# Handing three quarters of a small row copy from ScalarE to GpSimd, freeing a PSUM bank at once, and turning the first expert rows one head earlier

## The chip, the cores and the metric

The kernel runs on one core of a Trainium2 chip. The metric is the device time of one execution in microseconds. The engines are named as in the profile: PE is TensorE, with its weight loads shown as PEld; ACT is ScalarE, DVE is VectorE, POOL is GpSimd, SP is SyncE, which here only issues DMAs.

## The reference, cut to what matters

Two layers work on x of 4 batches, 256 queries, 128 features. The second layer is what the change touches: a 16-head cross attention with 512 keys per batch, then a mixture of experts with the single best of 8 experts for each token.

```python
# layer 1, attention: 16 heads of 8 features, an integer mask over keys
scores = jnp.einsum('bhsd,bhtd->bhst', qh, kh) / math.sqrt(D_K)
scores = jnp.where(mask == 0, jnp.float32(-1000000000.0), scores)
attn = jax.nn.softmax(scores, axis=-1)
out = jnp.einsum('bhst,bhtd->bhsd', attn, vh)
# layer 1, experts: one expert per token
routing_indices = jnp.argmax(router_logits, axis=-1)
for e in range(E):
    g, u = xe @ gate_w[e].T, xe @ up_w[e].T
    out = out + where(mask, (silu(g) * u) @ down_w[e].T, 0.0)
```

## The kernel before, in words

Layer 0 comes first and is not touched. Then the second attention runs in 16 **units** (`UNITS`), four heads (`GH`) of one batch each, and each unit in four steps (u, j), one head per step. Every engine has its own instruction stream, written out by hand in the same order of (u, j); engines meet only at semaphores. Small jobs of other batches (norms, projections, routing) are hung beside these steps by the table `BESIDE1`: at (7, 3), for example, `("lg", 0)` is the routing logits of batch 0.

One head's life: PE forms the scores by query (`scores_q`, L1249) six heads ahead (`LEAD`), DVE takes their masked row maxima (`maximum`, L1000) and, when four heads are complete, splits the negated maxima of the unit into two bf16 parts. PE turns these into 8 rows (`turn_max`, L1347) in PSUM bank "M", at step j = 2 of the unit before. ACT then copies the 8 rows into the query operand `qst`, once for each of the four heads (`minus_max_rows`, L713). Those 8 rows, together with a constant selector in the key operand, add minus the maximum inside the scores matmul. PE forms the scores by key (`scores_k`): L1317 writes the mask for j = 0 and 1, ACT's `set_bias` (L739) writes it for j = 2 and 3, and L1322 accumulates the products. ACT exponentiates (`exps`, L729), and PE multiplies by the values (`weigh`, L1336) in bank "A" during steps 0 and 1 of the next unit. ACT copies the result out (`copy_out`, L720), PE turns it back by token (`turn_out`, L1114) in bank M at step 3, and DVE normalises it.

Banks A and M are used by many jobs in turn. `claim` makes PE wait until the job before has been emptied, `copied` makes an engine wait for the same event. So the order in which jobs hold a bank is fixed. In steps 2 and 3, bank M goes from the maxima's rows to `turn_out`: PE's `turn_out` waits until ACT has copied the rows. Bank A goes from the logits `lg` to `weigh` of the next unit; for batches 0 to 2 the logits are emptied by DVE's `one_hot` (L924, L926), one step after PE has written them and behind that step's maxima and the normalisation.

When a batch's tokens are routed, DVE computes each token's place, and POOL scatters the rows into bins in DRAM (`scatter`, L582). After the third batch's queue, the tables of experts are made (`tabA`, `tabB` at (14, 2)), SP starts the weights of the first steps, and POOL gathers the rows of the first expert steps (`rows_in`, L590). POOL's stream before the change holds no step loop for this stage: its jobs stand one behind another, each waiting for its input.

The experts run as 16 pipelined steps after the units. PE turns the gathered rows (L1409), ACT copies them (L771), PE forms gate and up (L1402, L1403), ACT and DVE form the activation (L766, L1087, L1092), PE turns it (L1418) and multiplies by the down weights (L1429, L1430), DVE adds the residual (L1099) and POOL scatters the result (L616). Steps -2 and -1 of the pipeline fill it: they stand between the last unit's exponentials and its `weigh`. The remaining jobs of batch 3 hang beside the expert steps by `BESIDE2`.

## Time and profile before

| what | value |
|---|---|
| median of 3 runs | 303.01 us (302.84 to 304.63) |
| the profiled execution's own time | 306.6 us |
| its span | 304.8 us |
| granted PE clock, mean over the span | 0.943 |
| PE busy | 251.7 us, 83% |
| DVE busy | 187.6 us, 62% |
| ACT busy | 174.1 us, 57% |
| POOL busy | 92.3 us, 30% |

The units run from about 86.5 us to 234 us of the span, the expert steps from there to the end. Busy shares are averages over stages. Matmuls are pipelined and their ends are modelled, so PE's busy time says that it had work in hand, not that it ran at its peak.

### The profile page before, as it was taken

How to read it: one execution, taken by the hardware profiler on the slowest of the kernel's cores; microseconds unless marked ns; L12 is line 12 of the kernel's file. 1: busy time of each engine (PE TensorE's matmuls, PEld its weight loads, DVE VectorE, ACT ScalarE, POOL GpSimd, SP SyncE). 2: the span in 40 equal slices, each digit the busy share in tenths (PEclk: the TensorE clock that was granted, in tenths of full speed). 3: DMA queues.
4: the chain of work that ended last, by engine and by line, in shares of the span. 5: the costliest groups of instructions: out<-in, count | busy, mean ns of one | idle time of the engine just before them, and what ended most of it. 6: DMA issues, size and time to landing. Idle time of an engine off the chain costs nothing.

```text
span 304.8 us, 5698 instructions
## 1 busy us (share of the span) xinstructions
PE 251.7 (83%) x1920; PEld 130.2 (43%) x1920; DVE 187.6 (62%) x659; ACT 174.1 (57%) x305; POOL 92.3 (30%) x108
## 2 busy tenths in 40 slices
PE   0799998696788899999998898798977499687991
PEld 0345666465343454444443343334433255344551
DVE  3190956849989768797787677746851157323440
ACT  1167464433057897888887878848777143313340
POOL 2543692604303300021201130001353303565533
PEclk9999999879799999999999999959979989779997
DMA  6990456241373899400029995201046812666500
GB/s 183 395 402 6 109 150 150 72 135 37 99 171 100 166 297 298 137 28 2 0 68 303 425 341 142 73 1 37 0 157 201 330 15 87 212 211 186 174 19 7
DMA packets 21451, 45.15 MB, mean 148 GB/s; under 512 B 1798, under 2 KB 16525, under 8 KB 20464
## 3 DMA queue, kind: packets, MB, share of 16 engines
q1 hardware_dynamic: 9936, 31.11, 32.4%
q10 hardware_dynamic: 9824, 10.00, 11.7%
q0 software_dynamic: 1664, 3.69, 3.5%
q8 instruction: 16, 0.26, 0.4%
q14 instruction: 11, 0.09, 0.1%
HBM read 30.85 MB, written 13.93 MB: 147 GB/s over the span
## 4 chain that ended last, share of the span: by engine, by line
PE 35%; ACT 15%; DVE 9%; issue 7%; another core or an unknown queue 4%; POOL 1%; POOLq 0%; DVEq 0%; ACTq 0%
ACT p_region L729 8%; PE banks L1336 7%; PE banks L1322 6%; PE banks L1249 5%; PE banks L1402 5%; DVE scores_unused L1000 4%; ACT q_region L713 3%; PE banks L1317 3%; PE banks L1429 3%; PE banks L1114 2%; ACT ctx_region L720 1%; PE banks L1418 1%; ACT banks L739 1%; DVE q_region L1087 1%
## 5 line engine op out<-in xcount | busy, mean ns | idle before, releaser
L1000 DVE CUSTOM_DVE_ANT_0 scores_unused<-banks,mask_bias 128x512 bf16<-128x512 f32 x128 | 82.6, 688 | 22.6 <-PE banks L1249 22.0
L729 ACT ACTIVATE p_region<-banks 128x1024 f32<-128x1024 f32 x64 | 65.1, 1018 | 28.6 <-PE banks L1322 28.3
L500 POOL TENSOR_TENSOR ln_rstd<-ln_var_eps,minus_half 128x2 f32<-128x2 f32 x16 | 12.2, 765 | 120.8 <-DVE ln_var_eps L809 120.8
L1249 PE MATMUL banks<-k_region,q_region 80*128 80x512 bf16 x128 | 41.9, 397 | 4.0 <-DVE max L1000 3.3
L1322 PE MATMUL banks<-q_region,k_region 80*128 80x256 bf16 x256 | 39.9, 280 | 0.7 <-ACT banks L739 0.7
L1336 PE MATMUL banks<-p_region,values 128*9 128x256 f32 x512 | 35.4, 398 | 2.3 <-DVE mask_bias L926 2.3
L739 ACT ACTIVATE banks<-mask_bias_by_key 128x1024 f32<-128x1024 bf16 x32 | 32.9, 1028 | 1.5
L1322 PEld LDWEIGHTS banks<-q_region,k_region 80*128 80x128 bf16 x256 | 22.6, 99 | 16.3 <-issue 9.6
L1402 PE MATMUL banks<-k_region,q_region 128*64 x64 | 24.6, 512 | 3.6 <-issue 2.7
L766 ACT ACTIVATE q_region<-banks 128x352 f32<-128x352 f32 x16 | 7.4, 464 | 34.1 <-PE banks L1403 25.6
L1403 PE MATMUL banks<-k_region,q_region 128*64 128x352 f32 x64 | 24.7, 513 | 0.0
L582 POOL DMA_INDIRECT binned_dram<-token_rows,mask_bias x8 | 8.2, 1024 | 50.4 <-issue 50.4
L616 POOL DMA_INDIRECT out_dram<-q_region x16 | 16.0, 998 | 19.5 <-DVE q_region L1099 16.3
L1249 PEld LDWEIGHTS banks<-k_region,q_region 80*128 80x128 bf16 x128 | 10.9, 100 | 21.1 <-DVE max L1000 11.0
L1087 DVE SCALAR_TENSOR_TENSOR q_region<-q_region,banks 128x352 f32<-128x352 f32 x16 | 8.3, 520 | 17.9 <-ACT q_region L766 12.2
L1429 PE MATMUL banks<-k_region,q_region 128*64 (+1 forms) x96 | 14.6, 290 | 4.8 <-DVE q_region L1099 4.8
L1114 PE MATMUL banks<-constants,token_rows 128*128 128x128 f32 x32 | 7.1, 307 | 13.8 <-DVE token_rows L815 12.1
L1336 PEld LDWEIGHTS banks<-p_region,values 128*9 128x9 f32 x512 | 11.2, 91 | 16.9 <-issue 7.4
L590 POOL DMA_INDIRECT q_region<-binned_dram,mask_bias x16 | 15.6, 975 | 8.6 <-issue 4.7
L1114 PE MATMUL banks<-constants,ctx_region 128*128 128x128 f32 x40 | 8.9, 305 | 9.3 <-ACT q_region L713 5.5
L713 ACT ACTIVATE q_region<-banks 8x1024 bf16<-8x1024 bf16 x16 | 16.0, 998 | 0.7 <-PE banks L1347 0.7
L1430 PE MATMUL banks<-k_region,q_region 128*64 128x128 f32 (+1 forms) x96 | 14.6, 290 | 0.0
(147 smaller groups left out, 451.4 us busy)
## 6 DMA issues: line engine op xcount, KB each, us to landing
binned_dram<-ctx_region ACTq DMA_DIRECT2D x2, 4626.0 KB, 25.9
k_region<-experts_dram SPq DMA_DIRECT2D x17, 544.0 KB, 4.1
k_region<-k_parts_dram SPq DMA_DIRECT2D x4, 1152.0 KB
k_region<-experts_dram SPq DMA_DIRECT2D x1, 3808.0 KB, 19.8
q_region<-q_parts_dram SPq DMA_DIRECT2D x12, 192.0 KB
k_region<-mask1k_dram SPq DMA_DIRECT2D x1, 2048.0 KB, 11.9
k_region<-mask_dram SPq DMA_DIRECT2D x1, 2048.0 KB, 16.0
k_parts_dram<-q_region SPq DMA_DIRECT2D x4, 384.0 KB, 2.6
```

The source lines that it names most:

```text
L616: g.indirect_dma_start(out_d, bass.IndirectOffsetOnAxis(ap=gin[:, s - 1, 2 * D:ROW].bitcast(U32), axis=0), yo[:, (s - 1) % YBUFS, :], None ...
L713: emptied(a.activation(dst, src.unsqueeze(1).broadcast_to([MROWS, GH, SQ]), ACT.Copy), f"X{u}")
L729: a.activation(pt[:, u % 2, j, :, :].rearrange("p (c t) q -> p c (t q)", c=2), ps[:, c:c + 2, :], ACT.Exp, scale=float(D1) ** -0.5).then_i ...
L739: a.activation(ps[:, c:c + 2, :], m1kb[:, b, 2:6, :].rearrange("p (c t) q -> p c (t q)", c=2), ACT.Copy).then_inc(bias_set, 1)
L1000: return v.tensor_tensor_reduce(out=junk[:, q, :], in0=scores, in1=m1b[:, QT * (u // 4) + q, :], scale=1.0, scalar=-3e38, op0=ALU.add, op1 ...
L1114: last = m.transpose(bank(job)[:, t * P:(t + 1) * P], src(t), ident)
L1249: return m.matmul(out, qst[0:R, (u * GH + j) * SQ + q * P:(u * GH + j) * SQ + (q + 1) * P], kst[0:R, (u * GH + j) * SK:(u * GH + j + 1) * ...
L1322: last = m.matmul(ps[:, first + c, t * SQ:(t + 1) * SQ], kst[0:R, k:k + P], qst[0:R, (u * GH + j) * SQ:(u * GH + j + 1) * SQ], start=False ...
L1336: last = m.matmul(half(f"W{u}")[32 * j:32 * j + VW, :], v1[:, b * KT + t, u % 4 * GH + j, :], pt[:, u % 2, j, t, :], start=t == 0, stop=t ...
L1402: m.matmul(ps[0:HALF, 4 + k - 2 * nxt, 0:I], ginT[:, nxt, 0:HALF], first, start=True, stop=True)
L1403: last = m.matmul(ps[HALF:P, 4 + k - 2 * nxt, 0:I], ginT[:, nxt, HALF:P], second, start=True, stop=True)
L1429: m.matmul(ps[0:HALF, 6, 0:P], hT[0:rows, nxt, c - HALF:c], first[0:rows], start=n == 0, stop=n == 2)
```

## The change

It has five parts.

1. ACT copies the 8 rows of negative maxima only to the unit's first head (8x256 in place of 8x1024). POOL copies that block in SBUF to the other three heads (8x768), and PE waits for POOL's copy ahead of the unit's second head. POOL's stream of this stage is now written out by (u, j), so that its other jobs stand between these copies: at j = 2 the copy for the next unit comes first, then the jobs of that step.
2. For batches 0 to 2 DVE copies the logits out of bank A in the step in which PE writes them; `one_hot` reads the copy.
3. Step -2 of the expert pipeline (turn and copy the first gathered rows) is moved from behind the last unit's exponentials to behind its third head, step (15, 2). It turns into PSUM bank 4 in place of bank 0.
4. In an expert step PE's jobs of `BESIDE2` at (s, 0) stand between the gate and the up matmuls; before, they stood behind the turning of the rows.
5. Function definitions move ahead of the loops that now call them.

```diff
+ROWS_TURNED_AT = (15, 2)
 # POOL
-            inverse_root("s2", 3)
-            inverse_root("s3", 2)
-            output_bias(2)
-            inverse_root("s3", 3)
-            output_bias(3)
...
+            def max_rows_to_heads(u):
+                copied(pool, f"X{u}")
+                first = u * GH * SQ
+                src = qst[0:MROWS, first:first + SQ].unsqueeze(1).broadcast_to([MROWS, GH - 1, SQ])
+                dst = qst[0:MROWS, first + SQ:first + GH * SQ].rearrange("p (j q) -> p j q", j=GH - 1)
+                g.tensor_copy(dst, src).then_inc(max_rows, 1)
...
             pool.wait_ge(ids_set, 1)
-            for b in PHASE_BATCHES[0]:
-                inverse_root("s4", b)
-                scatter(b)
...
+            max_rows_to_heads(0)
+            for u in range(UNITS):
+                for j in range(GH):
+                    if j == 2 and u + 1 < UNITS:
+                        max_rows_to_heads(u + 1)
+                    for kind, b in BESIDE1.get((u, j), []):
+                        beside(kind, b)
 # ACT
-                dst = qst[0:MROWS, u * GH * SQ:(u + 1) * GH * SQ].rearrange("p (j q) -> p j q", j=GH)
-                emptied(a.activation(dst, src.unsqueeze(1).broadcast_to([MROWS, GH, SQ]), ACT.Copy), f"X{u}")
+                emptied(a.activation(qst[0:MROWS, u * GH * SQ:u * GH * SQ + SQ], src, ACT.Copy), f"X{u}")
...
+                    if (u, j) == ROWS_TURNED_AT:
+                        pipeline(step, -2, -1)
-            pipeline(step, -2, 0)
+            pipeline(step, -1, 0)
             copy_out(UNITS - 1)
 # DVE
+                if kind == "lg" and b < B - 1:
+                    arrived(dve, job)
+                    emptied(v.tensor_copy(te(0, b), bank(job)[:, 0:QT * E].rearrange("p (t e) -> p t e", e=E)), job)
+                    copied(dve, job)
 # PE
+                if j == 1:
+                    pe.wait_ge(max_rows, u + 1)
...
+                        if k == 0:
+                            for kind, b in BESIDE2.get((s, 0), []):
+                                beside(kind, b)
...
-                    m.transpose(ps[:, 0, 0:P], gin[:, s + 2, 0:D], ident)\
+                    m.transpose(ps[:, 0 if s + 2 else 4, 0:P], gin[:, s + 2, 0:D], ident)\
...
+                    if (u, j) == ROWS_TURNED_AT:
+                        pipeline(step, -2, -1)
             pe.wait_ge(moe_w_in, 32)
             pe.wait_ge(exp1, UNITS * GH - 1)
-            pipeline(step, -2, 0)
+            pipeline(step, -1, 0)
```

## Rows read from the trace of the kernel before

**Rows 1.** The page: busy time of each engine over the whole span.
```profile
PE 251.7 (83%) x1920; PEld 130.2 (43%) x1920; DVE 187.6 (62%) x659; ACT 174.1 (57%) x305; POOL 92.3 (30%) x108
```

**Rows 2.** Stretches of a unit: length, busy PE, PEld, DVE, ACT, POOL; PEclk, DMA share, GB/s.
```profile
158.40:167.20 8.80, 7.35 (x72) 3.21 (x72) 6.45 (x33) 5.94 (x7) 0.72 (x1) 1.00 0.96 285
167.20:175.90 8.70, 7.85 (x74) 3.67 (x72) 5.43 (x20) 7.38 (x10) 1.47 (x2) 1.00 1.06 418
193.20:206.30 13.10, 11.45 (x86) 4.50 (x84) 7.80 (x36) 7.50 (x11) 1.09 (x1) 0.74 0.15 43
```

**Rows 3.** Waits within the units: waiter, releaser, us in total, times, longest.
```profile
PE banks L1114 <- ACT q_region L713: 5.5, 11, 0.9
PE banks L1249 <- DVE max L1000: 3.3, 12, 0.8
PE banks L1336 <- DVE mask_bias L926: 2.3, 2, 1.2
PE banks L1317 <- ACT q_region L713: 0.6, 1, 0.6
```

**Rows 4.** Timeline of one unit's turn: start, us, instruction, idle before and releaser.
```profile
167.22 1.00 ACT L713 ACTIVATE q_region<-banks 8x1024 bf16<-8x1024 bf16 x1
168.13 1.00 ACT L729 ACTIVATE p_region<-banks 128x1024 f32<-128x1024 f32 x1
168.27 0.44 PE L1114 MATMUL banks<-constants,ctx_region 128*128 128x128 f32 x2 [0.59 <-ACT q_region L713]
171.81 0.61 PE L1322 MATMUL banks<-q_region,k_region 80*128 80x256 bf16 x4
```

**Rows 5.** Line L720, ACT's copy of 256 columns: min/median/max in ns.
```profile
L720 ACT ACTIVATE ctx_region<-banks x16: 364/366/384, 102.3 to 241.2; 128x256 f32<-128x256 f32 x16
```

**Rows 6.** Groups of POOL instructions: busy us, mean ns, idle before.
```profile
L512 POOL TENSOR_SCALAR mask_bias<-q_region 128x512 bf16<-128x512 uint8 x6 | 12.1, 2012 | 0.5
L520 POOL CAST q_region<-q_region 128x512 bf16<-128x512 f32 x4 | 2.4, 611 | 6.3 <-ACT q_region L652 6.3
```

**Rows 7.** Timeline: DVE's operations alone and beside POOL's.
```profile
52.54 0.61 DVE L815 TENSOR_SCALAR token_rows<-token_rows,ln_mean_var,ln_rstd 128x128 f32<-128x128 f32 x2
56.00 1.60 DVE L815 TENSOR_SCALAR token_rows<-token_rows,ln_mean_var,ln_rstd 128x128 f32<-128x128 f32 x2
...
56.36 1.16 POOL L522 TENSOR_TENSOR q_region<-q_region 128x512 f32<-128x512 f32 x1
...
181.05 0.69 DVE L1000 CUSTOM_DVE_ANT_0 scores_unused<-banks,mask_bias 128x512 bf16<-128x512 f32 x1
181.16 1.58 POOL L505 TENSOR_SCALAR token_rows<-token_rows,ln_mean_var,ln_rstd 128x128 f32<-128x128 f32 x2
```

**Rows 8.** Timeline of unit 8 around the logits' bank.
```profile
159.70 0.61 PE L1322 MATMUL banks<-q_region,k_region 80*128 80x256 bf16 x4
...
161.05 0.36 DVE L926 SCALAR_TENSOR_TENSOR mask_bias<-banks,mask_bias,constants 128x8 f32<-128x8 f32 x2
...
161.47 1.05 PE L1336 MATMUL banks<-p_region,values 128*9 128x256 f32 x16 [1.16 <-DVE mask_bias L926]
```

**Rows 9.** A half microsecond of unit 12, columns as in rows 2.
```profile
198.50:199.00 0.50, 0.50 (x9) 0.02 (x2) 0.00 (x0) 0.14 (x1) 0.00 (x0) 0.50 0.00 0
```

**Rows 10.** Timeline from the last unit to the experts.
```profile
223.79 1.09 POOL L590 DMA_INDIRECT q_region<-binned_dram,mask_bias  x1 [3.64 <-DVE mask_bias L982]
224.79 0.44 PE L1114 MATMUL banks<-constants,ctx_region 128*128 128x128 f32 x2 [0.92 <-ACT q_region L713]
230.99 0.60 PE L1322 MATMUL banks<-q_region,k_region 80*128 80x256 bf16 x4
234.54 0.51 PE L1402 MATMUL banks<-k_region,q_region 128*64 x1 [0.82 <-ACT q_region L771]
241.25 0.38 ACT L720 ACTIVATE ctx_region<-banks 128x256 f32<-128x256 f32 x1 [4.63 <-remote]
```

**Rows 11.** Line L590, the gathers of expert rows: from issue to landing.
```profile
DMA to landing us min/median/max: 2.8/4.8/6.3
```

**Rows 12.** Timeline of expert step 2 on DVE: the last batch's logits.
```profile
252.72 0.17 DVE L924 TENSOR_REDUCE mask_bias<-banks 128x2 f32<-128x16 f32 x1 [1.52 <-PE banks L1215]
```

More of the change, by code:

```diff
@@ L323, in build @@
         sq_ready, sq_used = sem("score_q_ready"), sem("score_q_used")
[L324 removed]
+        negmax1, max_rows = sem("negmax1"), sem("max_rows")
         st_ready, exp1 = sem("score_k_ready"), sem("exp1")
@@ L739, in set_bias, with step @@
                 a.activation(ps[:, c:c + 2, :], m1kb[:, b, 2:6, :].rearrange("p (c t) q -> p c (t q)", c=2), ACT.Copy).then_inc(bias_set, 1)
+            def step(s, par, there):
+                nxt = par ^ 1
+                if there(s + 1):
+                    act.wait_ge(gu_ready, s + 2)
+                    if s >= 1:
+                        act.wait_ge(h_done, s)
+                    a.activation(eg[:, nxt, :], ps[:, 4 - 2 * nxt, 0:I], ACT.Tanh, scale=0.5).then_inc(eg_done, 1)
+                if there(s + 2):
+                    act.wait_ge(gT_ready, s + 3)
+                    if s >= 0:
+                        act.wait_ge(gu_ready, s + 1)
+                    a.activation(ginT[:, par, :], ps[:, 0 if s + 2 else 4, 0:P], ACT.Copy).then_inc(gT_copied, 1)
+                for kind, b in BESIDE2.get((s, 0), []):
+                    beside(kind, b)
+                if there(s):
+                    act.wait_ge(hT_ready, s + 1)
+                    if s >= 2:
+                        act.wait_ge(y_ready, s - 1)
+                    for n, (c, rows) in enumerate(ITILES):
+                        last = a.activation(hT[0:rows, par, n * P:(n + 1) * P], ps[0:rows, 1, n * P:(n + 1) * P], ACT.Copy,
+                                            scale=0.5)
+                    last.then_inc(hT_copied, 1)
+                for kind, b in BESIDE2.get((s, 1), []) + BESIDE2.get((s, 2), []):
+                    beside(kind, b)
             minus_max_rows(0)
@@ L926, in one_hot @@
                     ins = v.scalar_tensor_tensor(rank[:, t, :], lgv[:, t, :], mxl[:, t:t + 1], C("rank8")[:, 0:E], ALU.is_equal, ALU.mult)
-                emptied(ins, f"lg{b}")
-                copied(dve, f"lg{b}")
+                if direct:
+                    emptied(ins, f"lg{b}")
+                    copied(dve, f"lg{b}")
+                else:
+                    chain(ins)
                 for t in range(QT):
@@ L1403, in step @@
                         last = m.matmul(ps[HALF:P, 4 + k - 2 * nxt, 0:I], ginT[:, nxt, HALF:P], second, start=True, stop=True)
+                        if k == 0:
+                            for kind, b in BESIDE2.get((s, 0), []):
+                                beside(kind, b)
                     last.then_inc(gu_ready, 1)
@@ L1433, in step @@
                     beside(kind, b)
+            turn_max(0)
+            for u in range(UNITS):
+                for j in range(GH):
+                    if GH * u + j + LEAD < GH * UNITS:
+                        scores_q(GH * u + j + LEAD)
+                    scores_k(u, j)
+                    if j == 0 and u >= 1:
+                        weigh(u - 1, 0)
+                    if j == 1 and u >= 1:
+                        weigh(u - 1, 1)
+                    if j == 2 and u + 1 < UNITS:
+                        turn_max(u + 1)
+                    if j == 3 and u >= 1:
+                        turn_out(u - 1)
+                    for kind, b in BESIDE1.get((u, j), []):
+                        beside(kind, b)
+                    if (u, j) == ROWS_TURNED_AT:
+                        pipeline(step, -2, -1)
+            pe.wait_ge(moe_w_in, 32)
             pe.wait_ge(exp1, UNITS * GH - 1)
-            pipeline(step, -2, 0)
+            pipeline(step, -1, 0)
             weigh(UNITS - 1, 0)
```

70 lines of the change are left out of this document (18 added, 52 removed).

## The prediction, made before the result was known

> **What bounds the kernel now.** I read the page's busy times first, then the stretches of single units, then the waits within the units, and only then the timeline. Over the span PE is busy 83%, DVE 62%, ACT 57%, POOL 30% [rows 1]: POOL has time to give, and no engine is full. The stretches are the first real answer. A unit takes 8.7 us, of which PE holds 7.85 us, ACT 7.38 and DVE 5.43 [rows 2]. So a unit is a ring of PE and ACT with under 1 us of air in it, and what stands in that air sets the pace. The list of waits names it: PE stands 5.5 us, eleven times, at `turn_out` until ACT has copied the rows of maxima, once 0.6 us at the mask matmul for the same copy, 2.3 us, twice, at `weigh` until DVE has emptied the logits, and 3.3 us for DVE's maxima [rows 3]. The timeline shows what the first looks like. ACT's 8x1024 copy starts at 167.22 and the next ACT instruction at 168.13, so the copy holds ACT 0.91 us; PE's `turn_out` follows at 168.27, 0.14 us after the copy's end, having stood 0.59 us [rows 4].
>
> **Part 1, the rows.** ACT's copy loses three quarters of its columns. The nearest row of the new size is L720, 256 columns, 366 ns [rows 5]; against 1.00 us that is 0.63 us less, sixteen times, 10 us of ACT. On the path lies only what PE waits for: in the shown unit 0.59 of the 0.63 us. Over the units I take the whole row of waits, 5.5 + 0.6 = **6.1 us** [rows 3]; the least is nothing (the copy as slow as before, a rival below), the most the 10 us. Late next is PE itself, which then goes straight on from the scores by key, or DVE's maxima, whose 3.3 us could grow. In the shown unit DVE has 3.3 us free of 8.7, in unit 8 2.3 us [rows 2], so I give back 0.5 us in all and keep up to 3 us for the range.
>
> POOL's copy is new. No row has 8x768 bf16. POOL's cast of 512 columns takes 611 ns, its uint8 operation on 512 columns 2012 ns [rows 6]; by columns that is 0.92 to 3.0 us, and I take **0.92** because the cast is the same kind of plain copy. It starts about 0.14 us after ACT's end, so, in the shown unit, at 167.22 + 0.37 + 0.14 = 167.73, and ends at 168.65, at worst at 170.75. PE needs it ahead of the second head's scores, at 171.81, after the change 0.59 sooner, at 171.22 [rows 4]. Even the slow end is covered, so the new wait costs nothing; it would from a copy of 3.5 us on. What is queued behind it on PE is everything, so past that point each us would count in all units. On POOL the scatters, norms and gathers now queue behind these copies and the copies behind them: a scatter pair is two instructions of about 1.1 us each, by the gather of the same kind at 1.09 us [rows 10], and a copy behind it still ends inside the same 2.6 us of slack. The reordering I cost at nothing, but for the gathers in part 3.
>
> POOL's copy may also hold up DVE. A DVE pair that takes 0.61 us alone took 1.60 us while POOL ran L522; the maxima do not show this, 0.69 us beside POOL's L505 [rows 7], which is their usual length. The Trainium skill, page SBUF — State Buffer, section "Who interferes with whom", says that a VectorE instruction in a two-port mode or with two SBUF inputs and a GpSimd instruction exclude each other, and that one with a single SBUF input goes free. The trace agrees in both cases. By that rule the maxima, with one input in PSUM, go free, and the sum is unchanged; were every DVE instruction to be held, it would be the slower rival below.
>
> **Part 2, the logits.** In unit 8 PE's scores end at about 160.3, `weigh` starts at 161.47, 1.16 us later, directly behind L926, which empties the bank [rows 8]. With the bank emptied a step earlier, before PE's next scores, that wait is gone: **2.3 us** for the two places [rows 3]. DVE gains one small copy per batch, about 0.2 us, in time in which it waits for PE's next scores; least gain 1.5 us, most 2.3.
>
> **TensorE's clock.** Unit 12 has the same wait as unit 8, but takes 13.1 us against 8.8 us; its clock falls from 2.4 to 1.2 GHz, mean 0.74 [rows 2], 0.50 right behind the wait [rows 9]. That is about 4.3 us lost in this execution. The profiled execution took 306.6 us, 3.6 us above the median of 303.0: most of that fall can be absent from a usual run. Against 306.6 I would count it fully (4.3), against the median not at all, with up to 2.5 us more for the range.
>
> **Part 3, the rows turned early.** Gain: PE stands 0.82 us for ACT's copy L771 before the first gate matmul [rows 10]. Loss: POOL's first gather is issued at 223.79; now POOL's copy for unit 15 goes first. ACT's copy for it ends PE's wait at 224.79 [rows 10]; taking off 0.14 and 0.63 it ends at 224.0, and with 0.14 and 0.92 the gather moves to 225.1, by 1.3 us. It lands 2.8 to 6.3 us later, median 4.8 [rows 11]: at 227.9 to 231.4. PE asks for it behind the scores of (15, 2), now at 230.99 + 0.6 [rows 10], after the change 0.92 us sooner for the wait gone there and perhaps 1.5 us more at full clock, so at 229.1 to 230.7. The median landing, 229.9, just meets it, the latest costs 2.3 us. Queued behind that wait are the last head's scores and, on ACT, its exponential. SP's later weights follow those scores. I take **0**, with bounds of -0.8 and +2.3. Whether ACT's 4.63 us stand at 241.25, for which no releaser is known [rows 10], moves, I cannot say; it stays.
>
> **Part 4, jobs between gate and up.** The same instructions, moved by half a step. It matters where DVE stands 1.52 us for the last batch's logits [rows 12]; PE's other work covers most. I take -0.3 us, between -0.5 and +0.5.
>
> **Sum.** Against the profiled execution: 306.6 - 6.1 + 0.5 - 2.3 - 0.3 = 298.4 with the clock's fall kept, 294.1 without it. Against the median: 303.0 - 8.2 = **294.8 us**. The two agree if the median does not hold the fall.
>
> **Rivals.**
> The clock gains more: a usual run holds part of a fall too, and it goes with the idle time ahead of it. For it: the fall stands right behind the 1.16 us wait; against it: unit 8 has that wait at full clock throughout. Time: 294.8 - 2.5 to 5, about 291. Chance 0.11.
>
> DVE or the gather takes half back: the maxima's waits grow by the 3 us allowed, and the gather lands late by 1.5 us. For it: 3.3 us of such waits are there already; against it: DVE's free time. Time: 294.8 + 4 = 298.8. Chance 0.15.
>
> The change does not do what it says: ACT's copy of a quarter of the columns is no quarter of the time, because it works on 8 partitions like no other row, or bank M is held by another job, so that `turn_out` waits as before. Then 2.3 us of the logits remain less a little in the transition: 301.5. Against it: 8x1024 at 1.00 us is about as long as 128x1024 elsewhere (the exponential, 1.00 us) [rows 4], so time goes by columns. Chance 0.08.
>
> Slower: POOL's copy holds DVE. If each of sixteen copies held a maximum for its whole 0.92 us and PE stood for it, that is 14.7 us against a gain of 8.2: 309.5. It decides from 0.51 us per unit on. For it: the stretched pair; against it: the maxima beside POOL at 0.69 us [rows 7]. The Trainium skill, page Perfetto Trace Analysis, section "Optimizing Scalar/DVE Operations", warns that VectorE and GpSimd share a read port, so that moving work between those two may not help; here the work comes from ScalarE. Chance 0.05.
>
> **How the numbers follow.** The forecast has 0.61, with a range of its own of 292.5 to 297.5. What a measurement can tell from no change is about 1%, so faster means below 300.0 us. Faster: forecast 0.61, clock 0.11, and of the DVE rival 0.12, together 0.84. Same: 0.03 of the DVE rival and 0.08, together 0.11. Slower 0.05. The range runs from 290.0 to 300.5 us: it leaves out the slower rival, the one that does nothing, and the far end of the clock's, 0.16.
>
> **What would show it.** ACT's L713 at about 0.37 us and no wait of `turn_out` on it longer than 0.3 us; a POOL copy near 0.9 us and no PE wait on it; `weigh` of units 7 and 11 without a wait for DVE; units of 8.1 to 8.3 us in place of 8.7; maxima still at 0.69 us. A PE wait at (15, 2) for a gather would show part 3 late. The prediction is wrong if the units keep 8.7 us, or if they shrink and the time from the last exponential to the end grows by as much.

## The result, and the profile after

The changed kernel takes 297.78 us (median of 10 executions, 294.10 to 299.48); the kernel before, run beside it, 304.36 us (301.91 to 306.96). The ratio is 0.977, 95% interval 0.972 to 0.982: 6.6 us less by the medians, 5.4 to 8.4 by the interval. The forecast was 294.8 us, 8.2 below its base of 303.0. So the direction and the outer range (290.0 to 300.5) held. The time lies 0.3 us above the range that the forecast had of its own, 292.5 to 297.5, and the gain came out smaller than the sum. Of the 3.0 us by which the time is above 294.8, 1.35 are the base: 303.0 was the median of three executions, 304.36 is that of the ten run beside the changed kernel.

The profiled execution of the changed kernel took 297.0 us, span 294.9. Lines moved: the rows copy is now L730 on ACT and L595 on POOL, `exps` L746, `set_bias` L756, `copy_out` L737, the maxima L1028, `scores_q` L1277, the mask L1347, the products by key L1352, `weigh` L1366, `turn_out` L1142, the gate L1415, the turned rows L1425, the gathers L586, the scatters L578. From the page, busy times ([rows 1] before) and the group of POOL's copy:

```profile
PE 247.7 (84%) x1920; PEld 128.1 (43%) x1920; DVE 188.2 (64%) x662; ACT 164.9 (56%) x305; POOL 105.3 (36%) x124
...
L595 POOL COPY q_region<-q_region 8x768 bf16<-8x768 bf16 x16 | 13.1, 816 | 69.8 <-ACT q_region L730 69.8
```

ACT gave up 9.2 us and POOL took 13.0. One unit turn of the changed kernel, from the timeline (start, us, what it waited for); it answers to [rows 4]:

```profile
164.18 0.36 ACT L730 ACTIVATE q_region<-banks 8x256 bf16<-8x256 bf16 x1
164.67 1.02 ACT L746 ACTIVATE p_region<-banks 128x1024 f32<-128x1024 f32 x1
...
164.59 0.44 PE L1142 MATMUL banks<-constants,ctx_region 128*128 128x128 f32 x2
...
167.79 0.41 PE L1347 MATMUL banks<-mask_bias_by_key,ident_bf 64*64 64x512 bf16 x4
...
164.97 0.97 POOL L578 DMA_INDIRECT binned_dram<-token_rows,mask_bias  x1 [0.30 <-issue]
165.94 0.81 POOL L595 COPY q_region<-q_region 8x768 bf16<-8x768 bf16 x1
```

`turn_out` follows ACT's copy without a stand. This is the worst place for POOL: its copy starts behind two scatters, 1.4 us after ACT's end, and still ends at 166.75, 1.04 us before PE's second head. The waits of PE over the units, 86 to 226 us, answer to [rows 3] (us in total, times, longest):

```profile
PE banks L1277 <- DVE max L1028: 4.4, 17, 0.8
PE banks L1142 <- ACT ctx_region L737: 1.7, 4, 0.7
PE banks L1415 <- ACT q_region L770: 1.1, 1, 1.1
PE banks L1377 <- ACT normed_T L691: 0.8, 3, 0.3
PE banks L1277 <- ACT p_region L746: 0.4, 2, 0.2
PE banks L1142 <- ACT q_region L730: 0.3, 1, 0.3
PE banks L1425 <- DMA q_region<-binned_dram,mask_bias: 0.3, 1, 0.3
```

The wait for ACT's rows went from 5.5 + 0.6 to 0.3 us, those for the logits from 2.3 to none; the wait for DVE's maxima grew from 3.3 to 4.4. PE never waits for POOL's copy. Three stretches of units (length, busy PE, PEld, DVE, ACT, POOL; PEclk, DMA share, GB/s) answer to [rows 2]:

```profile
155.50:164.20 8.70, 8.19 (x79) 3.98 (x79) 7.99 (x38) 6.87 (x11) 1.58 (x2) 1.00 0.85 269
164.20:172.20 8.00, 7.75 (x73) 3.62 (x72) 5.39 (x20) 6.80 (x10) 2.25 (x3) 1.00 1.04 397
188.80:197.20 8.40, 7.97 (x82) 3.76 (x81) 7.75 (x37) 6.86 (x11) 1.42 (x2) 1.00 0.23 67
```

PE is now 7.75 of 8.00 us busy in an ordinary unit. Unit 12, which took 13.1 us at a mean clock of 0.74, takes 8.4 at 1.00. But in this execution a fall appears where there was none; the same two units (0 and 1) of the changed kernel and then of the kernel before:

```profile
84.47:92.16 7.69, 6.04 (x36) 2.91 (x34) 7.32 (x29) 5.40 (x7) 1.29 (x2) 1.00 0.69 165
92.16:103.72 11.56, 10.92 (x71) 3.94 (x72) 8.33 (x30) 6.58 (x9) 5.62 (x8) 0.70 0.58 128
```

```profile
86.58:94.26 7.68, 5.87 (x36) 2.88 (x34) 7.31 (x29) 6.03 (x6) 0.47 (x1) 1.00 0.55 130
94.26:103.43 9.17, 8.19 (x71) 3.48 (x72) 7.85 (x30) 7.23 (x9) 4.86 (x7) 1.00 0.61 138
```

Last, the transition to the experts in the changed kernel ([rows 10] before):

```profile
221.78 0.33 PE L1425 MATMUL banks<-constants,q_region 128*128 128x128 f32 x1 [0.28 <-DMA q_region<-binned_dram,mask_bias]
...
224.09 0.51 PE L1415 MATMUL banks<-k_region,q_region 128*64 x1 [1.11 <-ACT q_region L770]
...
225.69 1.91 PE L1366 MATMUL banks<-p_region,values 128*9 128x256 f32 x32
...
229.30 0.95 POOL L586 DMA_INDIRECT q_region<-binned_dram,mask_bias  x1 [0.30 <-issue]
...
231.54 0.38 ACT L737 ACTIVATE ctx_region<-banks 128x256 f32<-128x256 f32 x1 [5.38 <-remote]
```

Counted from ACT's last rows copy (214.29 here, 223.74 before), the first gate matmul comes 1.0 us sooner, the last `weigh` 1.0 us sooner, `copy_out` only 0.26 us sooner (17.25 against 17.51), and the span ends 80.61 us behind that copy in place of 81.06. ACT's stand, 4.63 us before, is 5.38 now: it swallowed most of the gain made ahead of it.

**How times are compared below.** Executions differ in how long TensorE ran at 1.2 GHz. Each result holds the span and the mean granted clock c (1 at 2.4 GHz, 0.5 at 1.2), so the time at 1.2 GHz is 2(1 - c) times the span. Over 165 executions of the 14 kernels here, with a constant of its own for each kernel, one us at 1.2 GHz costs 0.31 us (standard error 0.01). "At the same clock" means the kernel's value at 28.5 us, the mean of the changed kernel; the margins are two standard errors. The runs were made on several chips (that of the changed kernel is not on record): with a constant for each chip too, the last column moves by up to 0.4 us, and differences between kernels from different chips by up to 0.7. Ratios leave disturbed executions out; medians and means hold all.

| kernel | executions | mean time | us at 1.2 GHz | at the same clock, against before |
|---|---|---|---|---|
| before | 63 | 305.7 | 34.0 | 0 |
| changed | 12 | 297.5 | 28.5 | -6.5 ± 0.7 |
| rows only (part 1) | 6 | 298.6 | 26.0 | -4.7 ± 1.0 |
| logits only (part 2) | 12 | 307.1 | 40.7 | -0.7 ± 0.7 |
| turned only (part 3) | 12 | 307.0 | 36.3 | +0.5 ± 0.7 |
| all but turned | 6 | 296.7 | 28.4 | -7.3 ± 1.0 |
| weights held | 6 | 295.8 | 25.3 | -7.2 ± 1.0 |
| rows held | 6 | 292.0 | 22.2 | -10.1 ± 1.0 |
| long ACT copy | 12 | 307.6 | 40.8 | -0.2 ± 0.7 |
| POOL thrice | 6 | 298.6 | 27.4 | -5.1 ± 1.0 |
| held, not turned | 6 | 291.3 | 22.2 | -10.8 ± 1.0 |
| two rows held | 6 | 292.3 | 21.0 | -9.4 ± 1.0 |
| held and filled | 6 | 289.6 | 15.1 | -10.3 ± 1.0 |
| held, filled, not turned | 6 | 289.4 | 16.7 | -11.0 ± 1.0 |

### The profile page after: what moved, and what is told of

Same layout as the page of the kernel before. It is cut to its first block, busy times and chain, and to the rows that moved or that the text cites. A ratio compares the mean times of both kernels' runs of the same rounds, so it can differ in the third digit from the quotient of the medians.

```text
span 294.9 us, 5735 instructions
## 1 busy us (share of the span) xinstructions
PE 247.7 (84%) x1920; PEld 128.1 (43%) x1920; DVE 188.2 (64%) x662; ACT 164.9 (56%) x305; POOL 105.3 (36%) x124
## 4 chain that ended last, share of the span: by engine, by line
PE 40%; DVE 12%; ACT 6%; issue 5%; another core or an unknown queue 5%; POOL 1%; POOLq 0%; DVEq 0%
PE banks L1352 7%; PE banks L1366 7%; PE banks L1277 7%; DVE scores_unused L1028 6%; PE banks L1415 6%; ACT p_region L746 4%; PE banks L1347 3%; PE banks L1443 2%; PE banks L1142 2%; PE banks L1148 1%; DVE q_region L1115 1%; ACT banks L756 1%; PE banks L1425 1%; PE banks L1432 1%
## 5 line engine op out<-in xcount | busy, mean ns | idle before, releaser
L1028 DVE CUSTOM_DVE_ANT_0 scores_unused<-banks,mask_bias 128x512 bf16<-128x512 f32 x128 | 82.5, 688 | 17.5 <-PE banks L1277 16.6
L746 ACT ACTIVATE p_region<-banks 128x1024 f32<-128x1024 f32 x64 | 65.5, 1023 | 29.6 <-PE banks L1352 29.0
L1277 PE MATMUL banks<-k_region,q_region 80*128 80x512 bf16 x128 | 41.9, 391 | 6.1 <-DVE max L1028 4.4
L1352 PE MATMUL banks<-q_region,k_region 80*128 80x256 bf16 x256 | 40.0, 280 | 0.1
L595 POOL COPY q_region<-q_region 8x768 bf16<-8x768 bf16 x16 | 13.1, 816 | 69.8 <-ACT q_region L730 69.8
L1366 PE MATMUL banks<-p_region,values 128*9 128x256 f32 x512 | 35.1, 395 | 0.0
L756 ACT ACTIVATE banks<-mask_bias_by_key 128x1024 f32<-128x1024 bf16 x32 | 32.9, 1028 | 1.5
L1352 PEld LDWEIGHTS banks<-q_region,k_region 80*128 80x128 bf16 x256 | 22.5, 99 | 15.5 <-issue 8.5
L1415 PE MATMUL banks<-k_region,q_region 128*64 x64 | 24.6, 505 | 2.8 <-issue 1.7
L634 POOL DMA_INDIRECT out_dram<-q_region x16 | 16.0, 998 | 19.9 <-DVE q_region L1127 16.7
L1277 PEld LDWEIGHTS banks<-k_region,q_region 80*128 80x128 bf16 x128 | 10.8, 99 | 26.0 <-DVE max L1028 15.2
L1443 PE MATMUL banks<-k_region,q_region 128*64 (+1 forms) x96 | 13.9, 281 | 4.7 <-DVE q_region L1127 4.7
L1142 PE MATMUL banks<-constants,token_rows 128*128 128x128 f32 x32 | 7.1, 307 | 12.6 <-DVE token_rows L834 10.9
L1366 PEld LDWEIGHTS banks<-p_region,values 128*9 128x9 f32 x512 | 11.2, 91 | 14.4 <-issue 7.8
L586 POOL DMA_INDIRECT q_region<-binned_dram,mask_bias x16 | 15.6, 976 | 4.8 <-issue 4.8
L578 POOL DMA_INDIRECT binned_dram<-token_rows,mask_bias x8 | 8.2, 1028 | 19.7 <-issue 19.7
L1022 DVE CUSTOM_DVE_ANT_0 p_region<-banks,mask_bias 128x512 f32<-128x512 f32 x16 | 10.9, 686 | 4.8 <-PE banks L1273 4.8
L1444 PE MATMUL banks<-k_region,q_region 128*64 128x128 f32 (+1 forms) x96 | 13.9, 281 | 0.0
```

The lines of the kernel that those rows point to most:

```text
L586: g.indirect_dma_start(gin[:, s, :], None, bins_d[ph], bass.IndirectOffsetOnAxis(ap=row_at[:, s:s + 1], axis=0))\
L634: g.indirect_dma_start(out_d, bass.IndirectOffsetOnAxis(ap=gin[:, s - 1, 2 * D:ROW].bitcast(U32), axis=0), yo[:, (s - 1) % YBUFS, :], None ...
L746: a.activation(pt[:, u % 2, j, :, :].rearrange("p (c t) q -> p c (t q)", c=2), ps[:, c:c + 2, :], ACT.Exp, scale=float(D1) ** -0.5).then_i ...
L756: a.activation(ps[:, c:c + 2, :], m1kb[:, b, 2:6, :].rearrange("p (c t) q -> p c (t q)", c=2), ACT.Copy).then_inc(bias_set, 1)
L1028: return v.tensor_tensor_reduce(out=junk[:, q, :], in0=scores, in1=m1b[:, QT * (u // 4) + q, :], scale=1.0, scalar=-3e38, op0=ALU.add, op1 ...
L1277: return m.matmul(out, qst[0:R, (u * GH + j) * SQ + q * P:(u * GH + j) * SQ + (q + 1) * P], kst[0:R, (u * GH + j) * SK:(u * GH + j + 1) * ...
```

## The experiments

**The parts, one at a time.** Four kernels undo parts of the change. Without part 1:

```diff
-                emptied(a.activation(qst[0:MROWS, u * GH * SQ:u * GH * SQ + SQ], src, ACT.Copy), f"X{u}")
+                dst = qst[0:MROWS, u * GH * SQ:(u + 1) * GH * SQ].rearrange("p (j q) -> p j q", j=GH)
+                emptied(a.activation(dst, src.unsqueeze(1).broadcast_to([MROWS, GH, SQ]), ACT.Copy), f"X{u}")
...
-            max_rows_to_heads(0)
...
-                    if j == 2 and u + 1 < UNITS:
-                        max_rows_to_heads(u + 1)
...
-                if j == 1:
-                    pe.wait_ge(max_rows, u + 1)
```

Without part 2:

```diff
-                if kind == "lg" and b < B - 1:
+                if kind == "lg" and b < 0:
...
-                direct = b == B - 1
+                direct = True
```

Without part 3:

```diff
-                    if (u, j) == ROWS_TURNED_AT:
-                        pipeline(step, -2, -1)
...
-            pipeline(step, -1, 0)
+            pipeline(step, -2, 0)
```

Part 4 goes back by moving the jobs of (s, 0) behind the turned rows. "Rows only", "logits only" and "turned only" are without the other three; "all but turned" is without part 3. POOL's stream by (u, j) stays in all.

Rows only:

> Only part 1: POOL copies the rows of maxima to three heads, in its stream by (u, j). Theory of the document (turn_out's wait for ACT's copy is all that PE gains): 6.1 - 0.5 = 5.6 us faster than the kernel before. Theory after reading the changed trace (units that have little of that wait, or that DVE holds, gain nothing; 0.4 to 0.65 us in the others): 4 to 4.5 us faster. Rival (POOL's copy holds DVE): no gain or slower. DVE's waits at weigh for the logits, 2.3 us, stay in all three; DVE's maxima waits grow by about 1 us in the second.

Measured: 298.50 us median, ratio 0.979 (0.971 to 0.987); at the same clock 4.7 ± 1.0 us. The second theory fits better, though 5.6 lies inside the margin; PE's waits for the maxima grew to 4.4 us, as it said. Unit lengths, in the one profiled execution of each and from one start of ACT's rows copy to the next, show where:

| unit | 2 | 3 | 4 | 5 | 6 | 7 | 8 | 9 | 10 | 11 | 12 | 13 | 14 |
|---|---|---|---|---|---|---|---|---|---|---|---|---|---|
| before | 8.91 | 9.61 | 8.56 | 8.86 | 9.19 | 8.43 | 10.23 | 8.69 | 8.81 | 8.43 | 13.09 | 8.70 | 8.80 |
| rows only | 8.43 | 9.61 | 8.04 | 8.86 | 8.54 | 8.29 | 9.91 | 8.05 | 8.80 | 7.79 | 9.59 | 8.31 | 8.80 |
| changed | 8.43 | 9.61 | 8.05 | 8.86 | 8.54 | 8.29 | 8.68 | 8.05 | 8.80 | 7.79 | 8.36 | 8.31 | 8.80 |

Unit 12 apart, where the clock had fallen, the gains add up to 3.79 us; units 3, 5, 10 and 14 gain nothing; in the kernel before, PE's wait for ACT's rows is 0.2 us or less in each of them. With 0.64 us for unit 12 (below, long ACT copy) it is 4.43. From the last rows copy to the end it is another 0.53 (81.06 to 80.53).

Logits only:

> Only part 2: DVE copies the logits of batches 0 to 2 out of bank A at once; ACT copies the rows to all four heads as before. Theory: the two waits at weigh, 2.3 us, go, and the time falls by 2.0 to 2.3 us. Rival (ACT's row copy is late next): the gained 1.16 us of units 7 and 11 turn into waits of turn_out for ACT, and the time falls by under 1 us. Rival (the clock's fall hangs on this wait): up to 4.3 us more where the kernel before has the fall, so over 4 us faster.

Measured: 308.76 us median, ratio 0.994 (0.988 to 1.000): a gain of 1.8 us by the ratio, at the edge of what can be told, and none by the median. In four of the twelve executions TensorE spent 20 to 29 us at 1.2 GHz, and they took 299.6 to 303.1 us; in the other eight it was 43 to 61 us, and they took 308.2 to 314.4. The profiled execution is one of the eight; its units 8, 9 and 12 show where the wait went and where the time was lost:

```profile
156.27:165.27 9.00, 8.49 (x79) 3.92 (x79) 7.96 (x38) 7.37 (x10) 0.74 (x1) 1.00 0.85 270
165.27:178.28 13.01, 12.42 (x75) 4.61 (x73) 5.41 (x20) 7.58 (x10) 1.45 (x2) 0.61 1.01 392
195.44:208.82 13.38, 12.89 (x85) 4.81 (x84) 7.96 (x37) 7.49 (x11) 0.99 (x1) 0.62 0.13 42
```

Unit 8 gained its 1.23 us (10.23 to 9.00). Unit 9 then lost 4.32 us (8.69 to 13.01) at a mean clock of 0.61, and unit 12 kept its fall. The wait went, as all theories said, and unit 12 fell without it, so the fall does not need this wait. Why the clock fell in unit 9 is not shown. The fit's -0.7 may be too small for this kernel: this fall cost more than the mean slope (by the row, 10.1 us at 1.2 GHz for 4.32 us, that is 0.43).

Turned only:

> Only part 3: the first expert rows are turned and copied at (15, 2), in bank 4; the rows of maxima are still copied by ACT. Theory: PE's 0.82 us stand ahead of the first gate matmul goes, but ACT's stand ahead of the last copy_out ends when it ended before, so the time is the same within 0.5 us. Rival (the stand is not tied to anything): 0.8 to 1.0 us faster. Rival (the gather is late for PE at (15, 2)): up to 2.3 us slower.

Measured: 307.73 us median, ratio 1.006 (1.000 to 1.012); +0.5 ± 0.7 us at the same clock. No gain, as the first theory had it, but not all of its reasons: PE's stand ahead of the first gate matmul did not go, it is 1.15 us. ACT's stand there is 5.61 us, and PE does not wait for the gather at (15, 2).

All but turned:

> The changed kernel without part 3: the rows are turned behind the last unit's exponentials, as before. Theory (part 3 is given back in ACT's stand ahead of the last copy_out): as long as the changed kernel within 0.5 us, so 6 to 7 us faster than the kernel before. Rival (part 3 is worth its 0.8 us): 0.8 to 1.0 us longer than the changed kernel. Its units should have the changed kernel's lengths, since part 3 begins at (15, 2).

Measured: 296.37 us median, ratio 0.980 (0.973 to 0.987); 0.7 ± 1.1 us below the changed kernel at the same clock. Part 3 is not missed. Counted from the last rows copy, the first gate matmul stands at 10.17 us here, 9.80 in the changed kernel and 10.80 before: of the 1.0 us only 0.37 are part 3's by this pair, and the rest would be ACT's shorter copy.

**Long ACT copy.** Only the length of ACT's copy goes back; POOL copies all the same.

```diff
-                emptied(a.activation(qst[0:MROWS, u * GH * SQ:u * GH * SQ + SQ], src, ACT.Copy), f"X{u}")
+                dst = qst[0:MROWS, u * GH * SQ:(u + 1) * GH * SQ].rearrange("p (j q) -> p j q", j=GH)
+                emptied(a.activation(dst, src.unsqueeze(1).broadcast_to([MROWS, GH, SQ]), ACT.Copy), f"X{u}")
```

> The changed kernel, but ACT copies the rows to all four heads as before; POOL copies them to three heads as well, and PE waits for POOL's copy. So only the length of ACT's instruction is undone. Theory (part 1 is worth what PE waited for ACT): ACT's copy takes 1.00 us again, turn_out waits 5 to 5.5 us again, and at the same clock the kernel is 4 to 5 us slower than the changed one, so 2 to 3 us faster than the kernel before. POOL's copy starts 0.63 us later and still ends ahead of PE. Rival (the gain comes from the order of POOL's stream or from the clock): no slower than the changed kernel by more than 1 us.

Measured: 309.71 us median, ratio to before 1.004 (0.994 to 1.014); 6.3 ± 0.9 us above the changed kernel at the same clock, 10.1 us in the mean. Its waits over the units:

```profile
PE banks L1143 <- ACT q_region L731: 4.9, 11, 0.9
PE banks L1278 <- DVE max L1029: 3.5, 13, 0.8
...
PE banks L1348 <- ACT q_region L731: 0.6, 1, 0.6
```

Of the 6.1 us of wait 5.5 are back, and the wait for maxima is back at 3.5. Units 2, 4, 9, 11 and 12 take 0.47, 0.51, and 0.6 us or more longer than in the changed kernel; unit 12 is 9.00 against 8.36 with no fall in either. The gain is ACT's length, not POOL's order. But the kernel is not 2 to 3 us faster than the one before, as was expected (-0.2 ± 0.7). The 10.1 us hold 3.8 of the clock (40.8 us at 1.2 GHz in place of 28.5, times 0.31). Of the 6.3 that are left, the units outside the fall and the stretch behind the last rows copy (81.36 against 80.61) show about 5; the rest is not accounted for, unless the falls of this kernel cost more than the mean slope, as the one in logits only did.

**POOL thrice.** POOL makes its copy three times.

```diff
-                g.tensor_copy(dst, src).then_inc(max_rows, 1)
+                for r in range(2):
+                    g.tensor_copy(dst, src).then_inc(rows_again, 1)
+                    pool.wait_ge(rows_again, 2 * u + r + 1)
+                g.tensor_copy(dst, src).then_inc(max_rows, 1)
```

> The changed kernel, but POOL makes its copy three times, one behind the other, so that PE's release comes 1.7 to 2.0 us later (0.815 us each and a semaphore between). Theory (slack of about 2.6 us ahead of the second head's scores; DVE's maxima go free beside POOL): within 1 us of the changed kernel at the same clock, maxima still at 0.69 us, PE's wait on POOL's copy under 1 us over all units. Rival (no such slack, PE waits for POOL in each unit): 0.5 us or more in each of 15 units, over 7 us slower. Rival (POOL's copies hold DVE): maxima of 0.75 us or more in the mean, and 5 us or more slower.

Measured: 299.35 us median, ratio 0.983 (0.951 to 1.014); 1.4 ± 1.1 us above the changed kernel at the same clock. From its page and its waits:

```profile
L1031 DVE CUSTOM_DVE_ANT_0 scores_unused<-banks,mask_bias 128x512 bf16<-128x512 f32 x128 | 82.5, 687 | 18.6 <-PE banks L1280 17.8
```

```profile
PE banks L1350 <- POOL q_region L598: 1.2, 2, 0.7
PE banks L1428 <- DMA q_region<-binned_dram,mask_bias: 1.7, 1, 1.7
```

Three times the copies leave the maxima at 687 ns, so POOL's copy does not hold them. PE waits for POOL in two units only, 9 and 13, the ones where scatters stand ahead of the copy: there the slack was about 1 us, elsewhere more than the added 1.7. So neither rival came, but the theory was a little too kind: the wait is 1.2 us in place of under 1, and units 9 and 13 are 1.3 us longer together. The Trainium skill, page SBUF — State Buffer, section "Who interferes with whom", lets a VectorE instruction with at most one SBUF input, outside its two-port modes, go free beside GpSimd; the trace agrees for the maxima, as in the prediction. The gathers behind the copies came later, and PE waited 1.7 us for the one of part 3. Behind them scatters and gathers follow each other on POOL, 0.3 us apart, and beside them other engines stand:

```profile
229.31 0.38 PE L1369 MATMUL banks<-p_region,values 128*9 128x256 f32 x1 [0.34 <-issue]
...
230.87 0.95 POOL L586 DMA_INDIRECT q_region<-binned_dram,mask_bias  x1 [0.30 <-issue]
...
232.84 1.31 PE L1369 MATMUL banks<-p_region,values 128*9 128x256 f32 x4 [1.02 <-issue]
232.87 0.46 ACT L768 ACTIVATE q_region<-banks 128x352 f32<-128x352 f32 x1 [6.84 <-remote]
```

Of `weigh`'s last nine matmuls five come singly, some 0.7 us apart, with no wait that the trace shows. The other four, and ACT's first expert activation, begin 1.0 us behind the end of the last gather (230.87 + 0.95 = 231.82).

**What holds ACT ahead of the last `copy_out`.** In eight traces (before, changed, the four of the parts, weights held, long ACT copy) `copy_out` begins 1.28 to 1.39 us behind the end of POOL's last gather, and in all but weights held near the end of the weights' transfers too. In POOL thrice it is 2.37 us, since there `weigh` itself was late. Two kernels separate the two. Weights held:

```diff
-            sp.wait_ge(st_ready, UNITS * GH)
+            copied(sp, f"W{UNITS - 1}")
             for s in range(STAGES_SOONER, PHASE_STEPS[0]):
```

> The changed kernel, with SP's weights of expert steps 3 to 7 held until ACT has made the last unit's copy_out, so that no weights move during ACT's stand of 5.38 us. Theory A (the stand hangs on POOL's last row gather, whose end lay 1.28 to 1.39 us ahead of copy_out in all six traces so far): the stand stays, within 0.5 us, and the weights of steps 3 to 7 come some 8 us later than before, so the time is the same or up to 5 us longer. Theory B (it hangs on the weights' transfers, which end 0.6 to 1.1 us after copy_out begins): copy_out follows weigh by 0.1 to 0.3 us, 3.5 to 4 us sooner, and the time falls by up to 3 us if the late weights cost nothing.

Measured: 295.82 us median, ratio 0.983 (0.973 to 0.993); 0.7 ± 1.1 us below the changed kernel at the same clock. The timeline, then a stretch inside the stand:

```profile
228.75 0.95 POOL L586 DMA_INDIRECT q_region<-binned_dram,mask_bias  x1 [0.30 <-issue]
...
231.01 0.38 ACT L737 ACTIVATE ctx_region<-banks 128x256 f32<-128x256 f32 x1 [5.37 <-remote]
```

```profile
228.00:231.00 3.00, 0.00 (x0) 0.00 (x0) 0.00 (x0) 0.00 (x0) 1.39 (x2) 1.00 0.39 121
```

The weights are gone from the stand (DMA share 0.39; 0.98 in the changed kernel), and the stand is the same to 0.01 us. Theory B falls. Rows held:

```diff
                 if kind == "pos" and b == 2:
                     scatter(b)
+                    copied(pool, f"W{UNITS - 1}")
                     for s in range(ROWS_SOONER // 2, ROWS_SOONER):
                         rows_in(s)
```

> The changed kernel, with POOL's gathers of the rows of expert steps 4 to 7 held until ACT has made the last unit's copy_out; the weights move as before. Theory A (the stand hangs on POOL's last gather, or on the gathers as such): copy_out starts about 1.3 us after the end of the second scatter, or right behind weigh, so at 226.5 to 228 on the changed kernel's scale in place of 231.5, and the time falls by 3 to 4 us less what PE's turns of rows 4 to 7 then wait. Theory B (it hangs on the weights' transfers): copy_out stays at its place relative to the last unit within 0.5 us, and the time is the same or a little longer.

Measured: 292.03 us median (290.28 to 293.44), ratio to before 0.969 (0.959 to 0.979); 3.6 ± 1.1 us below the changed kernel at the same clock, 5.5 us in the mean.

```profile
227.31 1.91 PE L1367 MATMUL banks<-p_region,values 128*9 128x256 f32 x32
...
229.29 0.38 ACT L738 ACTIVATE ctx_region<-banks 128x256 f32<-128x256 f32 x1 [1.50 <-PE banks L1367]
...
229.95 0.99 POOL L586 DMA_INDIRECT q_region<-binned_dram,mask_bias  x1 [3.19 <-DMA binned_dram<-token_rows,mask_bias]
```

```profile
228.00:231.00 3.00, 2.21 (x30) 0.81 (x22) 1.14 (x4) 0.38 (x1) 0.99 (x1) 1.00 1.03 396
```

`copy_out` follows `weigh` by 0.07 us (227.31 + 1.91 = 229.22), where the changed kernel has 3.94 (225.69 + 1.91 = 227.60 to 231.54). In the stretch in which PE, DVE and ACT did nothing in weights held, PE is busy 2.21 us, with the weights moving at 396 GB/s. From the last rows copy to the end it is 75.60 us in place of 80.61: 3.86 us for the stand (13.39 against 17.25), the rest behind it, where the clock's fall at 233 to 236 us is gone. Theory A holds in that the stand goes with the gathers. Two rows held asks for the size:

```diff
                     for s in range(ROWS_SOONER // 2, ROWS_SOONER):
+                        if s == ROWS_SOONER - 2:
+                            copied(pool, f"W{UNITS - 1}")
                         rows_in(s)
```

> The changed kernel with the gathers of rows 6 and 7 alone held until the last copy_out; rows 4 and 5 are gathered as in the changed kernel. Theory A, by size (the stand ends 1.28 to 1.39 us behind the end of the last gather of the run): copy_out at about 229.0 on the changed kernel's scale, that is 14.75 us behind the last copy of the rows of maxima, between the 17.25 us of the changed kernel and the 13.39 us with all four held; the time about 1.3 us above the kernel with four held, less what earlier rows give. Rival (the stand needs a run of more than two gathers, or hangs on the last one as such): 13.4 us or 17.2 us.

Measured: 292.56 us median, ratio 0.961 (0.954 to 0.968); 0.7 ± 1.3 us above rows held at the same clock.

```profile
226.93 1.92 PE L1368 MATMUL banks<-p_region,values 128*9 128x256 f32 x32
...
227.77 0.96 POOL L586 DMA_INDIRECT q_region<-binned_dram,mask_bias  x1 [0.30 <-issue]
...
229.71 0.38 ACT L739 ACTIVATE ctx_region<-banks 128x256 f32<-128x256 f32 x1 [2.28 <-PE banks L1368]
```

`copy_out` lies 14.28 us behind the rows copy, between 13.39 and 17.25, but 0.98 us behind the gather's end, not 1.3. Two gathers hold ACT for 0.9 us, four for 3.9. (`weigh` ends at 228.85 here.) So the stand grows with the run of gathers, while the fixed distance of 1.3 us is not confirmed. How gathers on POOL do this stays open: `weigh`'s matmuls are on record as issued long before, the trace calls the releaser "remote", and in POOL thrice PE's own issue was slow. Loads of instructions (DMA queues q8 and q14) do not tell the kernels apart: rows held has one over q14 at 227.5 to 228.0 us, beside `weigh`, and no stand; weights held has the stand and none over q14 there.

**Part 3 without the stand.** Held, not turned is rows held with the diff "without part 3".

> The changed kernel with the gathers of rows 4 to 7 held until the last copy_out, and without part 3 (the first rows are turned behind the last unit's exponentials). Theory (part 3 saves PE about 1 us ahead of the last weigh, and only ACT's stand behind the gathers ate it): 0.8 to 1.0 us slower than the kernel with the gathers held and part 3 in. Rival (part 3 is worth nothing in itself): the same within 0.4 us at the same clock.

Measured: 291.18 us median, ratio 0.958 (0.951 to 0.966); 0.7 ± 1.3 us below rows held at the same clock. The theory fell: with the stand gone part 3 still gains nothing. `copy_out` comes 0.35 us later without it (13.74), and the end is 75.38 us behind the rows copy in place of 75.60.

**The clock.** Held and filled gives PE work in two stands of rows held:

```diff
                 if kind == "l3T":
+                    if b == 1:
+                        for _ in range(8):
+                            m.matmul(half(job)[:, 0:P], W("wQ"), W("wQ"), start=True, stop=True)
                     pe.wait_ge(ln3_done, b + 1)
...
+                    if (u, j) == (0, 2):
+                        claim(pe, "X1")
+                        for _ in range(3):
+                            m.matmul(half("X1")[:, 0:P], W("wQ"), W("wQ"), start=True, stop=True)
                     if GH * u + j + LEAD < GH * UNITS:
```

> The kernel with the gathers of rows 4 to 7 held, and PE given work in two of its stands ahead of a fall of the clock: 8 f32 matmuls of 128 columns (their result is overwritten) ahead of the wait for the normalised rows at 74 to 77 us, and 3 at (0, 2), where PE stands 0.84 us for DVE's maximum. Theory (the clock falls behind such stands): the fall at 77 to 81 us, or the one at 91 to 102, goes or is shorter, and the time is 1 to 4 us below the kernel with the gathers held. Rival (these stands are not what it hangs on): the falls stay, and the time is the same or up to 1 us longer by the added matmuls.

Measured: 289.51 us median (288.02 to 291.51), ratio 0.953 (0.947 to 0.960). Units 0 and 1 of rows held, then of this kernel:

```profile
85.38:93.70 8.32, 6.79 (x35) 3.27 (x35) 7.95 (x30) 5.39 (x6) 1.81 (x3) 0.84 0.45 108
93.70:105.34 11.64, 11.32 (x74) 4.27 (x73) 7.82 (x28) 6.59 (x10) 5.08 (x7) 0.67 0.67 160
```

```profile
83.57:91.26 7.69, 6.81 (x42) 3.65 (x41) 7.32 (x29) 5.39 (x7) 1.28 (x2) 1.00 0.55 130
91.26:100.43 9.17, 8.19 (x71) 3.48 (x72) 7.83 (x30) 6.58 (x10) 5.60 (x8) 1.00 0.64 150
```

Both falls, at 77 to 81 and at 91 to 102 us, are gone in this execution, and units 0 and 1 take 3.10 us less. Over six executions the time at 1.2 GHz is 15.1 us in place of 22.2 (held, not turned and two rows held, run on the same chip as this kernel, have 22.2 and 21.0); at the same clock the two kernels differ by 0.2 ± 1.3 us, so the gain of 2.4 us in the mean goes with the clock. Which of the two fillings did it was not separated. At (15, 2) PE now stood 1.64 us for the gather of part 3:

```profile
218.33 0.47 PE L1429 MATMUL banks<-constants,q_region 128*128 128x128 f32 x1 [1.64 <-DMA q_region<-binned_dram,mask_bias]
```

The last kernel takes part 3 away from it (held, filled, not turned):

> The kernel with the gathers of rows 4 to 7 held and PE's two stands filled, but without part 3: the first rows are turned behind the last unit's exponentials. Theory (with the units this fast the gather of part 3 comes late: PE stood 1.64 us for it at (15, 2)): 0.5 to 1.5 us below the kernel that has part 3, about 288.5 us. Rival (part 3's saving of PE's 0.8 us ahead of the first gate matmul and its late gather cancel): the same within 0.5 us. Rival (part 3 is a gain): 0.8 us or more longer.

Measured: 289.15 us median (286.31 to 293.73), ratio to before 0.946 (0.941 to 0.951); 0.7 ± 1.3 us below held and filled at the same clock. This is the fastest version by the median, 5.4% below the kernel before, though the two filled kernels are not told apart, and neither the theory nor the first rival is decided. Three pairs with and without part 3 (changed and all but turned, rows held and held not turned, the two filled ones) each favour leaving it out by 0.7 us, none beyond its own margin.

## Why the prediction held, point by point

**The forecast as a whole.** It named the direction and the two largest sources, the rows and the logits. By its time, 297.78 us is nearer to the rival in which DVE or the gather takes half back (298.8) than to 294.8, and of that rival's terms a part came true: 1.1 us more wait for maxima (3 allowed) and 0.28 us for the gather (1.5). 8.2 us were promised; side by side it is 6.6 by the medians and 6.8 by the means, and at the same clock 6.5 ± 0.7. Over all executions, most of them from other chips, the means are 305.7 and 297.5, again 8.2, but 1.7 of these are the clock's (5.5 us less at 1.2 GHz, times 0.31), which the sum had put at nothing against the median. So terms missed in opposite directions, and where the means make the 8.2 look met, that is luck.

**Part 1, the rows: the mechanism right, the give-back too small.** ACT's copy takes 0.36 us (0.37 forecast), the waits of turn and mask for it went from 6.1 to 0.3 us. The step that failed is "I give back 0.5 us in all": PE's wait for maxima grew by 1.1 (3.3 to 4.4). So 5.8 - 1.1 = 4.7 us in place of 5.6; rows only shows 4.43 + 0.53 by its lengths and 4.7 ± 1.0 at the same clock. The 0.5 was read from a unit that is light for DVE (5.4 us busy), where units 3, 5, 6, 10 and 14 hold it for 7.4 to 7.9 us. The long ACT copy puts the waits back and the maxima's to 3.5.

**POOL's copy: the length right, the slack not everywhere.** 0.816 us for 0.92 forecast, and hidden. That a copy behind two scatters "still ends inside the same 2.6 us of slack" is true, but the scatters use up part of it: about 1 us is left in the two units behind them. The slower rival, by DVE held or PE waiting in every unit, is answered by POOL thrice.

**Part 2, the logits: right in the units.** 9.91 to 8.68 and 9.59 to 8.36 from rows only to the changed kernel: 2.46 us for 2.3 forecast. Alone it brought 0.7 ± 0.7 us at the same clock; in its profiled execution unit 8 gained 1.23 us and a fall in unit 9 cost 4.32.

**The clock: the place right, the account wrong.** The fall of unit 12 went, 4.73 us there with the other gains (13.09 to 8.36). The fall itself cost less than the 4.3 us of the prediction: its stretch of 8.8 us for unit 8 starts inside that unit, which takes 10.23 us, so unit 12 lost 2.86. The one that came in unit 1 costs 2.39 us (9.17 to 11.56). Nor was the profiled execution one with more falls than usual: it has 34.7 us at 1.2 GHz, the 63 executions of the kernel before 34.0 in the mean. The prediction asked whether a fall goes, not where the next one comes.

**Part 3: the sum right, the reasons not all.** 0 was forecast and nothing was gained. The 0.82 us stand ahead of the gate did not go: it is 1.11 us. In the code the wait for the exponential of (15, 2) stands ahead of the load of the expert's number and the gate; that exponential ends at 223.24, the gate begins at 224.09. That this order is the reason is argued, not tested. The gather was late by 0.28 us here, and by 1.64 once the rest was faster, as that part's bound of 2.3 allowed. And "it stays", of ACT's stand, was wrong: it stretched from 4.63 to 5.38 us and gave back most of what the transition had gained.

**Part 4: the place right, the worth not told.** DVE's stand for the last batch's logits is 1.52 us before and 1.52 to 1.53 in the three kernels without part 4 (rows only, logits only, turned only), and 0.90 in the changed kernel and in all but turned. No kernel leaves out part 4 alone, and its -0.3 us is within every margin here.

**What would show it.** ACT's copy, POOL's copy, `weigh` and the maxima came as listed, and the wait at (15, 2) that would show part 3 late is there. The units did not come as listed: of the thirteen in the table 4, 7, 9 and 13 take about the 8.1 to 8.3 us named (8.05 to 8.31), 11 takes 7.79, and the four with little wait for the rows keep 8.80 to 9.61.

## What to carry to other kernels

Price a removed wait unit by unit: here a unit with 0.2 us or less of the wait gave nothing, and the total of the wait over all units was the upper end, less the growth of the next wait in the list. When the trace calls a stand's releaser "remote", vary what runs beside it: here holding four gathers on an engine with time to spare gained more (5.0 us from the last rows copy to the end, 3.6 ± 1.1 over the whole at the same clock) than any part of the change but the first. And compare variants at equal time at the lower clock, for a part can be worth its price in the units and lose it in a fall of the clock further on.

## What the runs showed of the hardware that was not expected

- A run of indirect gathers issued by POOL delays a hand-over from PE to ACT that does not wait for them in the program: 3.9 us with four, 0.9 with two, 0.07 with none. In POOL thrice, behind a longer run, ACT's first expert activation stood 6.84 us and PE's matmuls came singly. The Trainium skill, page SBUF — State Buffer, section "Who interferes with whom", says that TensorE and ScalarE wait for no other engine at the ports of SBUF; ACT's exponential beside the first gathers keeps its 1.02 us, which agrees; by that rule the delay would lie elsewhere than in the ports, which no run here tests.
- Where the clock falls went with the kernel, in the one profiled execution of each: the three in which POOL copies no rows (before, logits only, turned only) fall in unit 12 and not in unit 1; the nine unfilled ones in which it does fall in unit 1 and not in unit 12; the two filled ones fall in no unit from 0 to 14. Logits only and long ACT copy fall in unit 9 as well, and three others in unit 0. What ties a fall to its place is not shown, and executions of one kernel differ: from 9 to 29 us at 1.2 GHz in held, filled, not turned. In layer 0 and behind it, where only the filled kernels change PE's work, a fall at 77 to 82 us comes in some and not in others. Eleven small matmuls in two stands of PE went with 7 us less at 1.2 GHz per execution, on average, and with 2.4 us less time.
